# Layer 1: the maxima's four rows go into the query stacks by one copy and two transfers

### Which function is being tuned?

```python
scores = jnp.einsum('bkgld,bksd->bkgls', q, k) * scale
scores = scores + encoder_attention_mask[:, :, None, :, :]
attn = jax.nn.softmax(scores, axis=-1)
out = jnp.einsum('bkgls,bksd->bkgld', attn, v)
out = out.transpose(0, 3, 1, 2, 4).reshape(b, l, H)
out = out @ Wo + bo
x = out + hidden_state
```

### Which lines change?

M transposes blocks of 4 columns instead of 98, so the four rows lie on partitions 0 to 3. ScalarE copies all four at once into a small tile `top`. Two transfers put them into rows 32, 33 and 96, 97 of the query stack: issued by ScalarE for the first pair, and by SyncE for the others, where they stand ahead of the copies of keys for a later pair. The first B of a pair waits for both transfers instead of the two copies. The planner's length for J goes from 103 to 43, and a memset of zeros falls away.

```diff
-LENGTH = {..., "J": 103, ...}
+LENGTH = {..., "J": 43, ...}
...
-    mz = sb("mz", [P, 2, CT, 98], F32R)
+    mz = sb("mz", [P, 2, CT, 4], F32R)
+    top = sb("top", [4, 2, ROW], F32R)
...
+    def place_rows(queue, p):
+        queue.wait_ge(s_rows, p + 1)
+        for e in range(2):
+            queue.dma_start(qst[64 * e + 32:64 * e + 34, p % SLOTS, :].bitcast(F32), top[2 * e:2 * e + 2, p % 2, :].bitcast(F32))\
+                 .then_inc(s_top[p % 2], 16)
...
         for p in range(KV1 - KSLOTS):
+            place_rows(sp, p + 1)
             sp.wait_ge(s_b, bb[("B", p, T1 - 1)])
             copy_keys(sp, kst, k1, p + KSLOTS, s_k)
...
+        for p in range(KV1 - KSLOTS + 1, KV1):
+            place_rows(sp, p)
...
-        pool.memset(mz[:, :, :, :].bitcast(F32), 0.0).then_inc(s_zero, 1)
...
-                for lo in (32, 96):
-                    act.activation(qst[lo:lo + 2, p % SLOTS, :], bank(at)[lo:lo + 2, :], ACT.Copy).then_inc(s_rows, 1)
+                if p >= 2:
+                    act.wait_ge(s_top[p % 2], 32 * (p // 2))
+                act.activation(top[:, p % 2, :], bank(at)[0:4, :], ACT.Copy).then_inc(s_rows, 1)
+                if not p:
+                    place_rows(act, p)
...
-                dve.tensor_reduce(mz[:, p % 2, :, 32:97:64], parts, AX.X, ALU.max, negate=True).then_inc(s_mh, 1)
+                dve.tensor_reduce(mz[:, p % 2, :, 0:3:2], parts, AX.X, ALU.max, negate=True).then_inc(s_mh, 1)
...
-                    mm = pe.matmul(bank(item)[0:98, qt * P:(qt + 1) * P], mz[:, p % 2, qt, :], ident[:, :],
+                    mm = pe.matmul(bank(item)[0:4, qt * P:(qt + 1) * P], mz[:, p % 2, qt, :], ident[:, :],
...
                 if t == 0:
-                    pe.wait_ge(s_rows, 2 * (p + 1))
+                    pe.wait_ge(s_top[p % 2], 32 * (p // 2 + 1))
```

More of the change, by code:

```diff
@@ L107 @@
                  "nmax", "max_hi", "max_hilo", "b_full", "masked", "exp", "pv", "maskP_bounded", "maskP_hi",
-                 "maskP_lo", "copied", "masked_by_pool", "zeros", "sums", "max_plus_hi", "osb", "rsum", "att",
+                 "maskP_lo", "copied", "masked_by_pool", "max_rows_in0", "max_rows_in1", "sums", "max_plus_hi", "osb", "rsum", "att",
                  "max_rows", "ramp_full", "ramp_done", "queries_split", "var", "rstd", "minus_half", "o_full", "y", "norm", "out"]
@@ L114 @@
 RANK = {"PE": "YMaXABWO", "DVE": "NDZTR", "ACT": "JESCP", "POOL": "G"}
-LENGTH = {"A": 28, "T": 50, "M": 35, "B": 24, "mask": 101, "W": 95, "D": 114, "C": 100, "P": 94, "J": 103, "E": 52, "G": 234, "N": 55, "Y": 46, "S": 55, "R": 86, "X": 46, "Z": 34, "O": 260}
+LENGTH = {"A": 28, "T": 50, "M": 35, "B": 24, "mask": 101, "W": 95, "D": 114, "C": 100, "P": 94, "J": 43, "E": 52, "G": 234, "N": 55, "Y": 46, "S": 55, "R": 86, "X": 46, "Z": 34, "O": 260}
 LATER = {"PE": 23, "DVE": 18, "ACT": 16, "POOL": 11}
@@ L1282, in layer1_attention @@
     s_low, s_mhi, s_mlo = sem("l1_maskP_bounded"), sem("l1_maskP_hi"), sem("l1_maskP_lo")
-    s_copy, s_padd, s_zero = sem("l1_copied"), sem("l1_masked_by_pool"), sem("l1_zeros")
+    s_copy, s_padd = sem("l1_copied"), sem("l1_masked_by_pool")
+    s_top = [sem(f"l1_max_rows_in{i}") for i in range(2)]
     s_sum, s_mg = sem("l1_sums"), sem("l1_max_plus_hi")
@@ L1476, in _ @@
                     dve.wait_ge(s_m, m_uses[("M", p - 2)])
-                else:
-                    dve.wait_ge(s_zero, 1)
                 dve.tensor_reduce(nmax[:, p % 2, :, :, 0], parts, AX.X, ALU.max, negate=True).then_inc(s_nm, 1)
-                dve.tensor_reduce(mz[:, p % 2, :, 32:97:64], parts, AX.X, ALU.max, negate=True).then_inc(s_mh, 1)
+                dve.tensor_reduce(mz[:, p % 2, :, 0:3:2], parts, AX.X, ALU.max, negate=True).then_inc(s_mh, 1)
                 dve.tensor_reduce(nmax[:, p % 2, :, :, 1].bitcast(F32R), parts, AX.X, ALU.max).then_inc(s_mg, 1)
@@ L1484, in _ @@
                 with nc.allow_low_precision(reason="an exact difference of two numbers, rounded once"):
-                    dve.tensor_reduce(mz[:, p % 2, :, 33:98:64], nmax[:, p % 2, :, :, :], AX.X, ALU.add).then_inc(s_ml, 1)
+                    dve.tensor_reduce(mz[:, p % 2, :, 1:4:2], nmax[:, p % 2, :, :, :], AX.X, ALU.add).then_inc(s_ml, 1)
             elif item[0] == "D":
@@ L1537, in _ @@
                 elif last[0] == "M":
-                    pe.wait_ge(s_rows, 2 * (last[1] + 1))
+                    pe.wait_ge(s_rows, last[1] + 1)
                 else:
```

### Where does the old version spend its time?

The page is one execution under the profiler, slowest core; times in us unless marked ns, Lnnn a source line. Parts: engine busy times, 40 slices in busy tenths (PEclk is TensorE's granted clock), DMA queues, the critical chain, the costliest instruction groups (busy, mean ns, idle before and its releaser), DMA issues.

```text
span 587.7 us, 10032 instructions; the slowest of 8 cores (580.8 to 587.7 us)
## 1 busy us (share of the span) xinstructions
PE 547.4 (93%) x3576; PEld 343.8 (58%) x3576; DVE 385.1 (66%) x1025; ACT 300.7 (51%) x402; POOL 230.0 (39%) x132
## 2 busy tenths in 40 slices
PE   4699999988999999899899989899999999999993
PEld 1587788975666666555489976554444444444331
DVE  0654235456768777731799847868888879879535
ACT  0423221235556656563032223278897897888840
POOL 0211131016556656563130035046565665566101
PEclk9999999989999999999999999779999999999997
DMA  8932179213435525503566735704043041200000
GB/s 219 265 139 71 50 183 200 78 50 83 111 76 122 129 69 126 159 2 109 179 243 195 238 43 99 142 38 54 9 53 42 16 58 14 30 1 1 1 0 36
DMA packets 27758, 54.85 MB, mean 93 GB/s; under 512 B 5581, under 2 KB 17678, under 8 KB 25790
## 3 DMA queue, kind: packets, MB, share of 16 engines
q1 hardware_dynamic: 19790, 46.96, 34.0%
q10 hardware_dynamic: 7920, 7.26, 4.2%
HBM read 35.33 MB, written 7.02 MB: 72 GB/s over the span
## 4 chain that ended last, share of the span: by engine, by line
PE 43%; DVE 3%; issue 3%; ACT 1%; DMA 0%; POOL 0%; SPq 0%; DVEq 0%; POOLq 0%
PE l_psR L1566 9%; PE l_psO L1616 8%; PE l_psB L1600 7%; PE l_psB L1596 5%; PE mid_psS L1180 4%; PE mid_acc L1169 4%; PE mid_psV L1142 1%; PE l_psB L1629 1%; DVE tile_b L1467 1%; PE l_psR L1573 1%; PE l_psB L1550 1%; PE l_psR L1636 1%; PE l_psB L1556 1%; ACT qst L1415 0%; DVE l_acc L1467 0%
## 5 line engine op out<-in xcount | busy, mean ns | idle before, releaser
L1467 DVE CUSTOM_DVE_ANT_0 tile_b<-l_psR,maskN 128x400 f32<-128x400 f32 (+1 forms) x256 | 133.8, 571 | 31.1 <-PE l_psR L1566 30.4
L1381 POOL TENSOR_TENSOR l_pt<-l_pt,l_maskT 128x1024 f32<-128x1024 f32 (+1 forms) x42 | 99.9, 2389 | 82.0 <-ACT l_pt L1422 82.0
L708 DVE TENSOR_REDUCE l_acc<-l_psR 128x1 f32<-128x424 f32 (+1 forms) x160 | 90.7, 591 | 29.9 <-PE l_psR L819 28.7
L652 ACT ACTIVATE l_pt<-l_psB 128x1024 f32<-128x1024 f32 x64 | 65.4, 1025 | 36.8 <-PE l_psB L844 36.3
L1437 ACT ACTIVATE l_pt<-l_pt 128x1024 f32<-128x1024 f32 x64 | 67.2, 1057 | 12.9 <-DVE l_pt L1493 6.8
L1566 PE MATMUL l_psR<-split_w,qst 64*128 64x400 f32 (+1 forms) x256 | 68.8, 440 | 2.6 <-DMA qst<-proj 0.9
L1566 PEld LDWEIGHTS l_psR<-split_w,qst 64*128 64x128 f32 x256 | 31.9, 189 | 58.3 <-DVE l_acc L1467 41.7
L819 PE MATMUL l_psR<-l_kst,l_qst 128*128 128x424 f32 (+1 forms) x160 | 57.2, 396 | 4.0 <-issue 3.6
L1616 PE MATMUL l_psO<-l_pt,V 128*32 128x512 f32 (+1 forms) x416 | 59.4, 605 | 0.8 <-ACT l_pt L1431 0.4
L807 PE MATMUL l_psB<-l_wvs,l_tok 128*128 128x512 f32 (+1 forms) x204 | 51.9, 409 | 4.5 <-DVE l_wvs L668 4.5
L558 POOL TENSOR_TENSOR l_chains<-l_pt 128x1024 f32<-128x1024 f32 x16 | 38.1, 2380 | 41.2 <-ACT l_pt L652 41.2
(11 more groups left out here) (153 smaller groups left out, 823.0 us busy)
## 6 DMA issues: line engine op xcount, KB each, us to landing
l_kst<-l_later_keys SPq DMA_DIRECT2D x36, 264.1 KB, 4.5
mid_w<-in_w SPq DMA_DIRECT2D x32, 256.0 KB, 4.1
l_later_keys<-tile_c ACTq DMA_DIRECT2D x24, 256.0 KB, 4.0
split_w<-proj SPq DMA_DIRECT2D x48, 100.1 KB, 3.7
l_kst<-proj SPq DMA_DIRECT2D x12, 264.1 KB, 4.6
l_qst<-proj SPq DMA_DIRECT2D x64, 32.0 KB, 2.3
tile_c<-in_wo SPq DMA_DIRECT2D x2, 1024.0 KB, 5.0
maskN<-in_maskN SPq DMA_DIRECT2D x2, 800.5 KB, 8.8
```

The costliest lines, as they stand in the source:

```text
L708: dve.tensor_reduce(acc[:, h % 2, qt, c:c + 1], psR[:, ring[item] % NR, 0:w], AX.X, ALU.max).then_inc(s_red, 1)
L1381: pool.tensor_tensor(probabilities(n, r), probabilities(n, r), mask_of(t, r), ALU.add).then_inc(s_padd, 1)
L1467: dve.tensor_tensor_reduce(junk[:, n % 2, 0:hi - lo], bank(at)[:, 0:hi - lo], maskN[:, qt % QT, lo:hi], 1.0, -3e38, ALU.add, ALU.max, acc[ ...
```

### What were the times without the change?

| what | value |
|---|---|
| median of 3 runs | 588.96 us (588.25 to 591.57) |
| the profiled execution's own time | 590.69 us |
| its span on the slowest core | 587.7 us |
| TensorE (PE) busy | 547.4 us, 93% |
| VectorE (DVE) busy | 385.1 us, 66% |
| ScalarE (ACT) busy | 300.7 us, 51% |
| GpSimd (POOL) busy | 230.0 us, 39% |
| the copies of J (L1415) | 16, median 590 ns each |

### What was expected?

TensorE was taken to set the pace in layer 1's attention, busy 23.95 of 24.00 us. Waits of 7 x 2.2 + 2.3 = 17.7 us, less about 4.5 back, left 13: 602 us predicted, range 595 to 609.

### What happened to the run time?

Slower: a run takes 3.5% more time than it did.

The kernel takes 610.33 us after the change beside 589.0 before: a ratio of 1.0347, 95% interval 1.0308 to 1.0386. Slower was forecast; the range ended at 609. The profiled execution took 609.19 us, with a span of 607.2 us on the slowest core. One of the executions, 662.08 us with the cores of one die at a lower clock, counts in the median and is left out of the ratio; the other four took 608.94 to 611.46.

The account below looks back on a forecast made before the run.

Parts of the forecast that it names:

- The price of one wait: First scores of each pair: path of 3.57 us for 1.37 before, so TensorE waits about 2.2 us, 2.3 in the last.
- the 2.3: Landing of the second transfer before a pair's first scores: 2.3 us, taken from the nearest transfer, the queries'.
- The four transposes: M on TensorE: transposing four rows rather than 98 still streams 128 columns per block, so it keeps its 0.54 us.
- a quarter back: Layer 1's attention: VectorE and ScalarE, 3 to 4 us free per 24, drain work during the wait, returning about 4.5 us.
- The term put at nothing: Waits in layer 1's attention: the prediction names no cost for the granted clock or for transfers meeting.
- The rival: Shorter copy places other work first, transfers land in about 1.2 us, nothing waits: 586 us; faster by over 0.5% given 0.05.
- ScalarE's saving: Layer 1's attention: dropping one of two copies of J, half of 1.20 us on ScalarE, buys little.

### Why the forecast had the direction right and the time too low

**The main cause** is that TensorE stands still at the head of every pair until the rows' transfers have landed: 11.2 us in eight waits, which come off a stage in which it had been busy 23.95 of 24 us. With the copy, the plan and both transfers kept, and only the wait on their landing taken away, the kernel took 589.99 us, 1.0013 of the kernel before (0.9986 to 1.0039), beside 610.33 with the wait.

**The price of one wait was set too high.** The forecast put the path from copy to landing at 3.57 us, 2.3 of them for the second transfer, which left 2.2 us per pair open and 17.7 in all. The path was 3.10 us in the second pair. The term that was too large is the 2.3: it was the time of a 32 KB transfer from the start of its issue to landing, and for the second 4 KB transfer it was some 1.7, 0.59 for the issue and 1.1 from its end to the first scores. The four transposes, kept at 0.54 us in the forecast, took 0.40. From the third pair to the sixth the plan also put one more raw score between the transposes and the scores; the waits of the six middle pairs were 0.86 to 1.70 us. The sixth was the longest of them all the same, since an exponential stood ahead of its copy on ScalarE and the copy started 1.1 us after the transposes had ended. The eight waits came to 11.2 us, plus some 0.3 us each: the six steps from the second to the eighth transposes grew by 8.9 us on the cores whose clock did not fall, their waits by 7.2. A part of that is the load of the first weights, 0.18 us, which ran under a matmul before and now comes behind the wait; the rest was not taken apart. The Trainium skill, "DMA: Bandwidth & Descriptors", section "Rules for kernel authors", says that two transfers to disjoint partition halves serialize and that one should be used. The trace shows the two issues one behind the other, 1.30 us for both; whether the transfers themselves serialize, no run here shows.

**The step that failed: "a quarter back".** The forecast let VectorE and ScalarE use the wait to drain what TensorE would have waited for later, 4.5 us. Nothing came back: the steps grew by more than their waits. TensorE runs its stream in order, so behind the waiting scores stand the raw scores that feed VectorE: in the second pair it finished the three banks of raw scores that it had and then stood 2.77 us, and its idle time ahead of the maxima rose from 31.1 to 44.6 us. Free time on an engine that another one feeds drained nothing while the feeder stood still.

These two errors nearly cancel, which is luck: 17.7 less 4.5 gave 13 us, and the eight waits with some 0.3 us behind each come to about 13.6 by estimate (11.2 and 8 x 0.3), with nothing back.

**The term put at nothing: losses behind the wait.** The forecast had no cost for what a wait does to the granted clock or for a transfer that meets another, and this is what took the time past its range. On three of eight cores of the profile the granted clock fell to its lower level twice between the second and the last pair, each time in the microseconds behind a wait of 1.6 to 1.7 us, and these took 154.9 us for that stretch and not 152.1; all cores had another fall behind the last pair's wait. Four idle matmuls in each wait took these falls away on all cores (152.5 us on each), and the end behind the last pair shrank from 45.6 to 46.0 us to 43.4 to 44.3. The Trainium skill, "TensorE: Matmul & The Clock Gate", section "What's actually happening", says that the clock is passed at 1.2 or 2.4 GHz by how busy the engine has lately been; the trace agrees, with a granted clock of 0.50 and 1.00. And the first pair's two small transfers can meet the 1 MB load of the output weights: with the planner's old length for the copy this made one core wait 4.55 us in place of 1.7 to 1.8; the profile of the change itself did not catch it. With the idle matmuls and that load held back the kernel took 603.62 us, inside the forecast's range. By the ratios of the two kernels to the one before (1.0347 and 1.0240), of 20.4 us of loss 14.1 are the waits themselves, with what the idle matmuls add, and 6.3, give or take 3, the clock and the load together. How these 6.3 split in the unprofiled executions is open.

**The rival** was that the shorter planned length puts other work ahead and nothing waits, for 586 us. The rows were in use about as fast as it asked, 1.1 us after the second issue, but the two issues alone took 1.30. With the planner's old length for the copy the kernel took 607.81 us, and with a length of 300, near the 3.1 us that the path takes, 606.47 with waits of 6.1 to 9.6 us left: it is not a matter of the length that the plan is told. That no more work was at hand, since raw scores may run only one pair ahead and the sums over values hang on exponentials, is read from the planner's rules. That ScalarE's saving buys little was right: without the wait the kernel was no faster than before.

### What carries over to other kernels?

A transfer that stands between two steps of an in-order engine costs its issue, its landing and the first weights behind it, here 0.6, 1.1 and 0.2 us for 4 KB; two small copies of 0.59 us each were cheaper than one copy and two 4 KB transfers. Before an operation goes from an engine with free time to a queue, look at how long the bound engine's stream can run between producer and consumer, and count the wait in full if that engine also feeds those with free time. In a program on many cores the slowest one sets the time: a wait that lowers the clock on some cores only is paid by all, as with the slowest core here, one of the three whose clock fell.

### What was not expected of the hardware?

- The clock's fall is not the same on all cores for one and the same stream: behind the second pair's wait of 1.6 us it fell on three of eight cores, not on the others. With the load of the output weights held back and no idle matmuls, such a fall at the sixth pair's wait of 1.7 us lengthened that step from 25.5 to 29.6 us on three cores.
- In the first pair the scores start 1.3 us from the end of the second 4 KB transfer's issue; it was 4.1 on a core on which a 1 MB load had been issued between that transfer and its twin.
- Transposing 4 columns instead of 98 made four transposes 0.40 us long instead of 0.54, with 85 ns instead of 167 for a weight load and 223 instead of 251 for a matmul, though each still streams 128 columns.
